# Scores four half tiles ahead of their products with V, with eight weight buffers, in one of four attention stages

## The diff under test

`LEAD`, the number of steps by which a score stands ahead of its V product in the list, becomes an attribute: 2 as before in the other three attentions, 4 in layer 1. There the buffers of weights (`NW`) become 8 instead of 6, and the deadlines for pieces, for the projections of later chunks and for the `shift` items (the negated maximum that the scores of a chunk need) move two steps earlier. The same items are computed.

```diff
@@ class Attention
+    LEAD = 2
     NQ, NW = 4, 4
@@ plan
-        items += [("score", 0), ("score", 1)]
+        items += [("score", x) for x in range(self.LEAD)]
...
-                take = max(share(sum(1 for m, it in left if m <= m0), self.first(m0 - 1) - 6 - x) for m0 in {m for m, it in left})
+                take = max(share(sum(1 for m, it in left if m <= m0), self.first(m0 - 1) - 4 - self.LEAD - x) for m0 in {m for m, it in left})
...
-                take = max(share(sum(1 for m, it in left if m <= m0), self.first(m0) - 4 - x) for m0 in {m for m, it in left})
+                take = max(share(sum(1 for m, it in left if m <= m0), self.first(m0) - 2 - self.LEAD - x) for m0 in {m for m, it in left})
...
-            while shifts and shifts[0][1] < x and x >= self.first(shifts[0][0] - 1) - 4:
+            while shifts and shifts[0][1] < x and x >= self.first(shifts[0][0] - 1) - 2 - self.LEAD:
                 turns.append(("shift", shifts.pop(0)[0]))
-            early = [it for it in turns if x >= self.first(it[1]) - 2]
+            early = [it for it in turns if x >= self.first(it[1]) - self.LEAD]
...
-            assert x + 2 >= steps or ("shift", self.step[x + 2][0]) in items, (x, self.step[x + 2])
-            one, two = ([("score", x + 2)], [("score", x + 3)]) if x + 2 < steps else ([], [])
+            soon = x + self.LEAD
+            assert soon >= steps or ("shift", self.step[soon][0]) in items, (x, self.step[soon])
+            one, two = ([("score", soon)], [("score", soon + 1)]) if soon < steps else ([], [])
@@ class LatentAttention(SummedAttention)
+    LEAD, NW = 4, 8
```

## What the kernel has to compute

```python
    xn = _layernorm(x, axis=-1)
    s = _L1_attn_ref(xn, L1_attn_Wq, L1_attn_Wkv_down, L1_attn_Wk_up, L1_attn_Wv_up, L1_attn_Wo)
    g = _silu(_L1_ffn_ref(xn, ...))
    x = x + s * g
...
        q = (x @ Wq.T).reshape(b, t, N_HEADS, HEAD_DIM)
        kv_latent = x @ Wkv_down.T
        k = (kv_latent @ Wk_up.T).reshape(b, t, N_HEADS, HEAD_DIM)
        v = (kv_latent @ Wv_up.T).reshape(b, t, N_HEADS, HEAD_DIM)
        scale = HEAD_DIM ** (-0.5)
        scores = jnp.einsum('bqhd,bkhd->bhqk', q, k) * scale
        attn = jax.nn.softmax(scores, axis=-1)
        out = jnp.einsum('bhqk,bkhd->bqhd', attn, v)
        out = out.reshape(b, t, N_HEADS * HEAD_DIM)
        return out @ Wo.T
```

## The kernel as it stood

| | us |
|---|---|
| median of 3 runs (5178.44 to 5181.41) | 5180.22 |
| profiled execution, its time | 5168.04 |
| its span | 5166.7 |

### Profiler output for the unedited kernel

One profiled execution on the slowest core, in us unless ns is written; L12 is line 12 of the kernel. 1 busy time (PEld: TensorE's weight loads), 2 busy tenths in 40 slices (PEclk: granted clock), 3 DMA queues, 4 the chain that ended last, 5 costly groups with the idle time before them and its releaser, 6 DMA issues. The chain is left out here.

```text
span 5166.7 us, 68811 instructions
## 1 busy us (share of the span) xinstructions
PE 4541.0 (88%) x27376; PEld 2213.2 (43%) x27376; DVE 3154.0 (61%) x4176; ACT 2497.4 (48%) x3813; POOL 2316.0 (45%) x1323
## 2 busy tenths in 40 slices
PE   5999999987886777868799999987799999999997
PEld 3444444445654333323322222223455555555554
DVE  4656565636666777762377777844465655566563
ACT  2344444446663555542256666651244444444443
POOL 0455555558771677870100000000166666666674
PEclk8999999989997999989799999997899999999998
DMA  0000000011110000000000000000000000000000
GB/s 32 3 3 3 3 3 3 3 33 29 37 26 12 2 2 2 1 1 23 3 2 2 1 2 1 1 3 6 10 3 3 3 1 3 3 3 1 3 1 9
DMA packets 61954, 36.81 MB, mean 7 GB/s; under 512 B 36308, under 2 KB 53888, under 8 KB 61376
## 3 DMA queue, kind: packets, MB, share of 16 engines
q1 hardware_dynamic: 61632, 32.41, 2.5%
HBM read 22.03 MB, written 1.05 MB: 4 GB/s over the span
## 5 line engine op out<-in xcount | busy, mean ns | idle before, releaser
L793 DVE TENSOR_REDUCE L_part<-banks 128x2 f32<-128x1024 f32 (+2 forms) x1600 | 1882.2, 1190 | 988.1 <-PE banks L644 847.7
L778 ACT ACTIVATE L_weights<-banks 128x1024 f32<-128x1024 f32 (+1 forms) x1600 | 1579.8, 1000 | 1048.3 <-PE banks L676 835.6
L702 PE MATMUL banks<-L_weights,L_V 128*32 128x512 f32 (+3 forms) x6400 | 1497.3, 603 | 5.6 <-ACT L_weights L778 3.6
L1000 POOL TENSOR_TENSOR L_wsum<-L_wsum,L_weights 128x1024 f32<-128x1024 f32 (+1 forms) x448 | 983.4, 2195 | 55.8 <-ACT L_weights L778 3.1
L983 POOL TENSOR_TENSOR L_wsum<-L_wsum,L_two 128x1024 f32<-128x1024 f32 x240 | 570.3, 2376 | 854.9 <-DVE L_two L967 852.6
L702 PEld LDWEIGHTS banks<-L_weights,L_V 128*64 128x64 f32 (+1 forms) x6400 | 283.3, 123 | 459.4 <-issue 396.9
L676 PE MATMUL banks<-L_QH,L_KH 64*128 64x512 f32 (+3 forms) x1664 | 431.7, 453 | 18.1 <-issue 10.2
L2510 POOL MEMSET F_xr<- 128x16 f32 x1 | 0.1, 126 | 934.6 <-POOLq L97 934.6
L644 PE MATMUL banks<-L_KH,L_QH 64*128 64x512 f32 (+3 forms) x1664 | 371.1, 428 | 31.6 <-ACT L_weights L778 17.5
L676 PE MATMUL banks<-L_QL,L_KH 64*128 64x512 f32 (+3 forms) x1664 | 371.8, 382 | 0.0
L676 PE MATMUL banks<-L_QM,L_onesrow 64*128 64x512 f32 (+3 forms) x1664 | 371.1, 380 | 0.0
(11 more groups left out here) (446 smaller groups left out, 5914.3 us busy)
## 6 DMA issues: line engine op xcount, KB each, us to landing
F_early<-F_V SPq DMA_DIRECT2D x63, 128.0 KB, 2.3
F_tab<-xpos SPq DMA_DIRECT2D x8, 512.0 KB, 4.5
F_h<-L_ffn_h_w SPq DMA_DIRECT2D x2, 1024.0 KB, 8.1
F_wqkv<-L_ffn_wqkv SPq DMA_DIRECT2D x2, 768.0 KB
L_cos<-rope_cos SPq DMA_DIRECT2D x1, 1024.0 KB, 5.0
L_sin<-rope_sin SPq DMA_DIRECT2D x1, 1024.0 KB, 7.0
out<-X SPq DMA_DIRECT2D x1, 1024.0 KB, 5.1
F_z<-F_x SPq DMA_DIRECT2D x32, 31.8 KB
```

The source lines that it names most:

```text
L702: mm = pe.e.matmul(O[r, c:BANK], self.V[g % 2][:, kt, h, :], self.W[x % self.NW][:, y, c:BANK], start=kt < starts, stop=kt >= tiles - starts)
L778: act.e.activation(self.W[x % self.NW][:, :, c:BANK], self.banks(it)[:, :, c:BANK], ACT.Exp, scale=self.scale).then_inc(self.exped, 1)
L793: dve.e.tensor_reduce(self.part[n % 3][:, pr, j, p, :], self.banks(it)[:, :, 0:wide], AX.X, ALU.max).then_inc(self.mx_read, 1)
L1000: pool.e.tensor_tensor(acc[:, :, c:BANK], acc[:, :, c:BANK], W[:, :, c:BANK], ALU.add).then_inc(self.summed, 1)
```

## Expected

No engine was taken as full; the rotation of three PSUM pairs holds PE. Savings of 8.2 + 3.6 + 17.0 + 2 = 31 us bound the gain; a fifth, 6 us, was taken, giving 5174 us, between 5158 and 5188.

## Measured

| | before | after |
|---|---|---|
| median of 8 runs each, us | 5180.33 (5177.45 to 5184.0) | 5170.14 (5154.44 to 5174.04) |
| span of the profiled execution, us | 5166.7 | 5168.8 |
| first piece of the stage to the gate product that follows it | 653.2 | 643.0 |

The account below looks back on a forecast made before the run.

Parts of the forecast that it names:

- the rotation of three PSUM pairs: On PE, a piece waits for the exponential of the score three places before it; 105.5 us over the stage, left unchanged.
- the products' wait for weights: On PE, products with V waiting for their weights; 8.2 us, which the longer lead can remove.
- the likeliest case: Whole program: time within 0.2% of the kernel before, chance 0.54; faster by over 0.2% had 0.33.
- ScalarE's for GpSimd's sums: In the steady part, GpSimd gets two steps more for its sums, worth 3.6 us.
- VectorE's for weights: VectorE's paired sums waited 17.0 us for weights, in four waits; part of that may go.
- 2 us of the tail: Near the stage's end POOL sets the pace; the lead lets it start on sums earlier, an estimated 2 us.
- The strongest way to slower: Earlier deadlines bunch pieces to three per pair of steps, PE waits more for reductions: 5192 us; slower had chance 0.13.

## Looking back

### Why the forecast held in time and missed the cause

The main cause of the 10.2 us is not that scores run further ahead, nor the two buffers. It is that the maximum of a chunk and its turn on TensorE (the shift) slid by one slot (two steps) against the products with V. In the old order VectorE's queue held a sum of two weight tiles (a paired sum), 2.66 us at chunk 12, between the last reductions of a chunk and its maximum, and TensorE stood for the negated maximum 24.0 us in the stage; after the change 0.3 us. With the earlier deadlines alone, lead and buffers as before, the stage took 642.6 us, with the whole change 643.0, and before it 653.2. With lead and buffers alone the program got slower, 5219.33 us against 5167.95. With the paired sums moved to other tiles and nothing else, the wait fell from 25.0 to 1.2 us and the stage to 629.4. That the place in the list gives the gain is shown; how a wait of 24 us became 10 us of time is shown only in part.

- The forecast said that the rotation of three PSUM pairs holds TensorE and stays as it is: right. Pieces waited 105.5 us for exponentials before and 105.4 after. Likewise the products' wait for weights was small (8.2 us) and went to 3.3.
- The time, forecast at 5174 us in a range of 5158 to 5188, came out at 5170.14. But the likeliest case was named as no more than 0.2% either way, and the ratio of 0.9973 (0.9962 to 0.9985) lies just beyond. That 5174 lies within 4 us of the result is luck.
- The sum was made of the wrong terms, and this is the step that failed. It added the products' waits for weights (8.2 us), ScalarE's for GpSimd's sums (3.6), VectorE's for weights (17.0) and 2 us of the tail to 31 us, and took a fifth. Of these the first fell to 3.3 and the third to 10.5, and the second rose to 27.9; with the earlier deadlines alone the stage was as short. The wait for the negated maximum, 24.0 us and one of the largest of TensorE in the stage, was not in it. The edit moved the shift, and the forecast asked of the earlier deadlines only whether they bunch pieces.
- The strongest way to slower, pieces bunched to three in a slot by the earlier deadlines, named the right lines and the wrong effect. The list had three pieces in one slot of each chunk before the change and has them after it, with four in one slot at the very start; pieces waited 9.0 us for reductions instead of 5.5. What changed is what stands between the pieces and the shift.
- The forecast said that GpSimd gets two steps more for its sums, and that its wait of 3.6 us may go: wrong. ScalarE's wait for GpSimd's adds rose from 3.6 to 27.9 us, and it was 28.4 with the earlier deadlines and only six buffers, so it does not come from the lead. GpSimd was busy as long as before in the stage (481.7 and 485.0 us), and the stage is 10.2 us shorter.
- The forecast gave the tail a gain of 2 us, since GpSimd could start on its sums earlier: wrong. The last V product was done 17.0 us sooner, but the last denominators waited 16.5 us for GpSimd's last sum instead of 9.7, so 6.8 of them were given back. The gate product starts 10.2 us after the end of that sum in all seven kernels measured, so GpSimd sets the end of the stage; no run made it faster alone.
- The wait for the negated maximum fell by 23.7 us over the stage, and TensorE's idle time did not change (142.4 and 142.1 us): 23.4 us of other waits grew, for GpSimd's last sum (6.8), for ScalarE's copies of the maximum (6.7), of scores for exponentials (6.4) and of pieces for reductions (3.5). What fell is TensorE's busy time for the same instructions, from 510.8 to 500.9 us. With the earlier deadlines alone it was the idle time that fell, by 15.7 us, and the busy time rose by 5.0. How much of the gain each of these gave or cost is open.
- The granted clock has a part in it that its mean hides. The mean over the stage is 0.91 in both kernels. But behind nine of the ten waits for the maximum of 1.7 us or more the clock was at its lower level in the kernel before, while TensorE worked, and behind no shift but the first in the kernel after. There it is low at the end, where TensorE is idle (0.77 from the last piece on, 0.83 before). How many of the 10.0 us of busy time this makes is open.

### What to carry to other kernels

A constant that says how far one kind of work runs ahead also moves every deadline that is written in it. List, before and after, what each in-order queue holds between a producer and the item that waits for it, and above all what a second engine does there: here TensorE waited 24.0 us behind one addition in front of a small reduction, and the waits for weights that the longer lead was to remove came to 8.2. When a change of lead gains, run its two halves apart. Here the half with the lead and the buffers cost 51 us when run alone, in part because it left the shift right ahead of the score that needs it, and gave nothing on top of the other. And follow a removed wait to the end of the stage: the engine that ends it, here GpSimd, decides what is left of the gain.

### What the runs showed of the hardware

VectorE's sum of two weight tiles from SBUF takes 1.22 us in some places and 2.66 us in others. At the shift of chunk 12 in the kernel before it started at 2148.05, GpSimd's adds ended at 2149.62, and it ended at 2150.71, about 1.1 us later. GpSimd's next add, into the accumulator, started at 2149.58 and took 2.26 us where it takes 1.28 undisturbed (the same add at 2143.47); that is 1.0 us longer, about the time until VectorE had finished. Each seems to stand still until the other is done, one after the other. The Trainium skill, SBUF — State Buffer, section "Who interferes with whom", says that a VectorE instruction with two SBUF inputs contends with a GpSimd instruction that reads SBUF, and that the port pair the two share is an exclusive lock. The trace agrees, with 2.66 us for 1.22. In the run with the longer lead, earlier joins and other pairs the same sum met GpSimd's adds for a moment only, and took 1.30 us.

After the wait of 2.33 us for the maximum, which ended at 2151.01, TensorE worked at half of its full clock, 1.2 instead of 2.4 GHz; the first window is of the kernel before, behind the shift, and PEclk is the third value from the end:

```profile
2152.00:2156.00 4.00, 4.00 (x19) 1.70 (x18) 0.41 (x1) 2.02 (x3) 3.86 (x2) 0.50 0.00 0
```

The second is of the kernel after, at the same shift without the wait:

```profile
2141.00:2145.00 4.00, 3.43 (x24) 1.46 (x22) 3.66 (x2) 3.94 (x7) 3.86 (x3) 1.00 0.00 0
```

The Trainium skill, TensorE: Matmul & The Clock Gate, section "What's actually happening", says that the throttled state is the default and that activity releases it. The trace agrees as far as that: the granted clock was 0.50 right behind the wait and 1.00 where there was none.

It is so at the other shifts too. In the kernel before ten of these waits took 1.7 us or more, and over the third and fourth us behind the shift's start the granted clock was 0.50 to 0.63 in nine of them and 1.00 in one (the wait of 2.69 us). In the kernel after it was 1.00 there at all fifteen shifts from 1722 us on.
